# Expert rows scattered to DRAM while routing, against an inverse permutation and gathers in the expert loop

## The diff under test

`rows_dram` becomes 17 regions of 2176 rows, one for each expert and one for padding. As soon as a group is routed, TensorE counts its ranks (with the counts of the groups before), VectorE turns them into addresses `place_ids`, and GpSimd scatters each tile of rows six times (`dispatch`), once for each choice: 96 indirect DMAs in all. A row carries its own row number in one more column, and the loop's adding scatter takes its indices from there. Padding is stored behind the last row of every region. A small table (`list_tiles`) gives each slot tile its expert and its first row; SyncE loads that tile by a plain DMA from a register address into one of 8 buffers. The inverse permutation, the gather indices and the gathers are gone. GpSimd makes the low parts of the first 13 of 19 weight pieces before the first dispatch; VectorE makes the other 6, the low parts of the shared expert's hidden values, and all eight of W2.

```diff
-ROW = D + E
+ROW = D + E + 1
+REGION = N + P
+TPR = REGION // P
@@ sync: loads of the loop
+            def step(j, k, i, tile_rows):
+                if not isinstance(j, int) or j >= U:
+                    sp.wait_ge(scattered[k % R], (i * (U // R) + k // R - 1) * 16)
+                sp.dma_start(rows[:, k, :], rows_dram[bass.ds(tile_rows[k], P), :]).then_inc(gathered[k], 16)
+
+            sp.wait_ge(tiles_listed, 1)
+            sp.wait_ge(pads_stored, 16 * (3 + E))
+            for k in range(RB):
+                sp.wait_ge(dispatched[k], 16 * G * TOPK * len(range(k, NGRP, RB)))
+            slot_tiles(sp, step, lambda i: turn_rows(sp, i))
@@ tensor
+            def rank(g):
...
+                nc.tensor.matmul(rank_ps[g], ones[:, :], before[:, g:g + 1, :].to_broadcast([P, G + 1, E]),
+                                 start=True, stop=False)
+                nc.tensor.matmul(rank_ps[g][:, 0:G, :], tri[:, :], chosen[:, g * G:(g + 1) * G, :], start=False, stop=False)
...
-                for r in range(TOPK):
-                    end = nc.tensor.matmul(inverse_ps, hot_slot[:, t % HOT, :, r], hot_tile[:, t % HOT, :, r],
-                                           start=t == 0 and r == 0, stop=t == T - 1 and r == TOPK - 1)
@@ vector
+            def place(g):
...
+                dve.wait_ge(ranked, g + 1)
...
+                nc.vector.tensor_scalar(place_ids[:, g * G:(g + 1) * G, :], top_places[:, :, 0:TOPK], -1.0, None, ALU.add
+                                        ).then_inc(places_made, 1)
...
-                if not static or j + R < ST:
-                    ids(gather_ids, j + R, k % R, gather_ids_made)
...
-                    ids(scatter_ids, j - 2, k2, scatter_ids_made)
@@ gpsimd
+            def dispatch(g):
+
+                pool.wait_ge(places_made, g + 1)
+                no_wait_in_dma()
+                for t in range(G):
+                    for r in range(TOPK):
+                        nc.gpsimd.indirect_dma_start(
+                            out=rows_dram,
+                            out_offset=bass.IndirectOffsetOnAxis(ap=place_ids[:, g * G + t, r:r + 1], axis=0),
+                            in_=rows[:, row_tile(g, t), :], in_offset=None).then_inc(dispatched[g % RB], 16)
...
+            for i in range(2, POOL_PIECES):
+                low_piece(pool, nc.gpsimd, i, low_made)
+            rstd(2)
+            for g in range(NGRP):
+                dispatch(g)
+
+
+            def step(j, k, i, nothing):
+                if not isinstance(j, int) or j >= 2:
+                    pool.wait_ge(scattered[(k - 2) % R], (i * (U // R) + (k - 2) // R + 1) * 16)
+                pool.wait_ge(c_y_made, j + 1)
                 no_wait_in_dma()
                 nc.gpsimd.indirect_dma_start(
-                    out=rows[:, k, :], out_offset=None, in_=rows_dram,
-                    in_offset=bass.IndirectOffsetOnAxis(ap=gather_ids[:, k:k + 1], axis=0)).then_inc(gathered[k], 16)
...
+                    out=sums[k % 2],
+                    out_offset=bass.IndirectOffsetOnAxis(ap=rows[:, k, D + E:ROW].bitcast(u32), axis=0),
+                    in_=y[:, k % R, :], in_offset=None, compute_op=ALU.add).then_inc(scattered[k % R], 16)
```

More of the change, by code:

```diff
@@ L82, in sparse_block @@
         gates_in, gate_tanh, half_tanh = sb("gates_in", [P, 2]), sb("gate_tanh", [P, 2]), sb("half_tanh", [P, 1])
-        rows = sb("rows", [P, G, ROW])
+        rows = sb("rows", [P, RB * G, ROW])
         xTh, xTl = sb("xTh", [P, KC * GT], f32r), sb("xTl", [P, KC * GT], f32r)
[L85 to L93, removed]
-        prefix = sb("prefix", [P, 2, 8 + E])
[L95 to L99, removed]
+        y, pad_tile = sb("y", [P, G, D]), sb("pad_tile", [P, ROW])
+        chosen, before = sb("chosen", [P, T, E], f16), sb("before", [P, NGRP, E], f16)
+        place_ids = sb("place_ids", [P, T, TOPK], u32)
+        tile_expert, tile_row = sb("tile_expert", [1, SW], i32), sb("tile_row", [1, SW], i32)
+        pad_row = sb("pad_row", [1, E], i32)
+        tri, ones = sb("tri", [P, P], f16), sb("ones", [P, P], f16)
+        base1 = sb("base1", [P, E])
+        places, top_places = sb("places", [P, 2, G, E]), sb("top_places", [P, G, 8])
+        earlier, count, tiles_of = sb("earlier", [P, E]), sb("count", [P, E]), sb("tiles_of", [P, E])
+        over = sb("over", [P, E, T])
+        prefix = sb("prefix", [P, 2, 8 + E])
+        passed = sb("passed", [P, 2, E])
+        table = sb("table", [P, 8])
         first = ExitStack()
@@ L211, in sparse_block @@
         s_down_done, s_out_made = sem("s_down_done"), sem("s_out_made")
[L213 to L217, removed]
+        before_made, ranked, places_made = sem("before_made"), sem("ranked"), sem("places_made")
+        pad_rows_made, table_made, table_turned, tiles_listed = (
+            sem("pad_rows_made"), sem("table_made"), sem("table_turned"), sem("tiles_listed"))
         vector_step, pool_step = sem("vector_step"), sem("pool_step")
-        gathered = [sem(f"gathered_{k}") for k in range(R)]
+        gathered = [sem(f"gathered_{k}") for k in range(U)]
         scattered = [sem(f"scattered_{k}") for k in range(R)]
@@ L237, in wait, with slot_tiles @@
                 eng.wait_ge(s, value)
[L239 to L247, removed]
+        def slot_tiles(eng, step, turn=None, drain=0):
             turn = turn or (lambda i: None)
-            experts = turn(0)
+            known = turn(0)
             for k in range(U):
-                step(k, k, 0, experts)
+                step(k, k, 0, known)
@@ L254, in slot_tiles @@
             last = ST // U
             with eng.Fori(1, last) as i:
-                experts = turn(i)
+                known = turn(i)
                 for k in range(U):
[L258 to L261, removed]
+                    step(i * U + k, k, i, known)
+            known = turn(last)
+            for k in range(ST - last * U + drain):
+                step(last * U + k, k, last, known)
@@ L263, in sparse_block, with turn_experts @@
         turns_made = [0]
-        def turn_experts(eng, i, before):
+        def turn_experts(eng, i, back):
             turns_made[0] += 1
-            regs = [eng.alloc_register(f"expert_{turns_made[0]}_{q}") for q in range(before + U)]
-            eng.load(regs, tile_expert[0:1, bass.ds(i * U - before, len(regs))])
-            return {q - before: bass.RuntimeValue.of_register_unchecked(reg, min_val=0, max_val=E - 1)
+            regs = [eng.alloc_register(f"expert_{turns_made[0]}_{q}") for q in range(back + U)]
+            eng.load(regs, tile_expert[0:1, bass.ds(i * U - back, len(regs))])
+            return {q - back: bass.RuntimeValue.of_register_unchecked(reg, min_val=0, max_val=E - 1)
@@ L289, in shared_low, with turn_rows @@
[L289 to L294, removed]
+        def turn_rows(eng, i):
+            turns_made[0] += 1
+            regs = [eng.alloc_register(f"row_{turns_made[0]}_{q}") for q in range(U)]
+            eng.load(regs, tile_row[0:1, bass.ds(i * U, U)])
+            return [bass.RuntimeValue.of_register_unchecked(reg, min_val=0, max_val=(E + 1) * REGION - P) for reg in regs]
@@ new lines, in x_tile, with row_tile, group_rows, all_lows_made @@
+        def x_tile(g, t):
+            return x_in[:, g % 2, t, :]
+        def row_tile(g, t):
+            return G * (g % RB) + t
+        def group_rows(g):
+            return slice(G * (g % RB), G * (g % RB) + G)
+        def all_lows_made(eng):
+            eng.wait_ge(low_made, POOL_PIECES)
+            eng.wait_ge(late_low_made, PIECES - POOL_PIECES)
+        def piece(i):
+            if i < 2:
+                return W1sh[:, i, :], W1sl[:, i, :], w1s[:, i, :], 2 * SI
+            if i == 2:
+                return tuple(w[:, :, :].rearrange("p c n -> p (c n)") for w in (W2sh, W2sl)) + (w2s[:, :], SC * D)
+            return tuple(w[:, i - 3, :, :].rearrange("p c n -> p (c n)") for w in (W1h, W1l)) + (w1[i - 3, :, :], W1C)
@@ L297, in _, with low_piece @@
+        def low_piece(eng, engine, i, made):
+            hi, lo, _, cols = piece(i)
+            eng.wait_ge(high_made, i + 1)
+            engine.tensor_tensor(lo, raw[:, i % RAW, 0:cols], hi.bitcast(f32), ALU.subtract).then_inc(made, 1)
         @block.sync
@@ L311, in load_ctx, with load_piece @@
                              ).then_inc(ctx_arrived, 16)
-            def load_piece(k, src, cols, made):
-                wait(sp, low_made, made)
-                sp.dma_start(raw[:, k, 0:cols], src).then_inc(raw_in[k], 16)
+            def load_piece(i):
+                before = i - RAW
+                if before >= POOL_PIECES:
+                    sp.wait_ge(late_low_made, before - POOL_PIECES + 1)
+                else:
+                    wait(sp, low_made, before + 1)
+                _, _, src, cols = piece(i)
+                sp.dma_start(raw[:, i % RAW, 0:cols], src).then_inc(raw_in[i % RAW], 16)
             def store_x2(g):
@@ L338, in second_weights, with store_pads, store_region_pads @@
```

(160 more changed lines are left out.)

383 lines of the change are left out of this document (165 added, 218 removed).

## The computation

```python
# x: (32, 64, 256); E = 16 experts, TOP_K = 6, I = 176, shared width 352
x = x + tanh(g_xattn) * xattn(layernorm(x), ctx, mask)
h = layernorm(x)                                  # 2048 rows of 256
probs = softmax(h @ gate_w.T)
weights, selected = top_k(probs, 6)               # not normalised
combine = zeros(2048, 16).at[rows, selected].add(weights)
moe = einsum('te,tei,ehi->th', combine, silu_and_mul(einsum('th,eoh->teo', h, w1)), w2)
shared = silu_and_mul(h @ shared_w1.T) @ shared_w2.T
x = x + tanh(g_ffn) * (moe + shared)
```

## The kernel as it stood

| what | value |
|---|---|
| median of 3 runs | 559.46 us (557.55 to 560.57) |
| profiled execution, its time / its span | 557.01 us / 555.2 us, granted TensorE clock 0.927 |
| busy us (share): PE, DVE, ACT, POOL | 403.9 (73%), 311.5 (56%), 222.9 (40%), 353.5 (64%) |
| gather of 128 rows, x111, median from issue to landing | 2.8 us |
| adding scatter of 128 rows, x111, median from issue to landing | 3.9 us (`sum_x`), 3.8 us (`sum_y`) |
| plain store of 512 KB to `rows_dram`, x4, the same | 3.2 us |
| rank counts of all tiles on TensorE (L527) | from 127.7 us |
| last scatter issued, last transfer of `part<-sum_y` begins | 532.0 us, 541.3 us |

### Its profile

One profiled execution on the slowest core, in us unless ns is written; L12 is line 12 of the kernel. 1 busy time (PEld: TensorE's weight loads), 2 busy tenths in 40 slices (PEclk: granted clock), 3 DMA queues, 4 the chain that ended last, 5 costly groups with the idle time before them and its releaser, 6 DMA issues.

```text
span 555.2 us, 9915 instructions
## 1 busy us (share of the span) xinstructions
PE 403.9 (73%) x2438; PEld 343.6 (62%) x2439; DVE 311.5 (56%) x1067; ACT 222.9 (40%) x588; POOL 353.5 (64%) x310
## 2 busy tenths in 40 slices
PE   2769898956885877777777777777777777777700
PEld 1548777855674766666666666666666666666600
DVE  6357977697995644544544545545545455445303
ACT  2324666352443443444444444444444444444300
POOL 0615563362423788888888888888888888888520
PEclk9966999888786999999999999999999999999855
DMA  8371754453031455555555555455555555554459
GB/s 269 86 226 51 236 150 149 153 153 86 1 117 41 90 81 88 88 81 89 84 84 88 81 86 89 78 87 88 79 86 88 81 87 85 82 87 84 58 122 360
DMA packets 45379, 59.66 MB, mean 107 GB/s; under 512 B 7052, under 2 KB 38158, under 8 KB 45360
## 3 DMA queue, kind: packets, MB, share of 16 engines
q0 software_dynamic: 21312, 30.02, 33.6%
q1 hardware_dynamic: 24048, 29.41, 16.8%
HBM read 35.94 MB, written 23.47 MB: 107 GB/s over the span
## 4 chain that ended last, share of the span: by engine, by line
DMA 28%; PE 27%; DVE 19%; issue 14%; ACT 6%; POOL 4%; DVEq 1%; SPq 1%; POOLq 0%
DMA rows<-rows_dram,gather_ids 24%; PE bank L412 5%; PE bank L414 5%; PE bank L413 4%; PE bank L606 4%; DVE gated L1155 3%; ACT gated L838 3%; DVE hTl L1168 2%; PE bank L573 2%; POOL rows L1259 2%; PE bank L433 2%; PE bank L465 2%; DMA part<-sum_y 1%; DMA sum_x<-y,scatter_ids 1%; DVE gather_ids L1005 1%
## 5 line engine op out<-in xcount | busy, mean ns | idle before, releaser
L1259 POOL DMA_INDIRECT rows<-rows_dram,gather_ids x111 | 109.8, 989 | 44.8 <-DVE scatter_ids L1005 30.1
L606 PE MATMUL bank<-const,rows 128*128 128x128 f32 x222 | 49.0, 303 | 84.5 <-DMA rows<-rows_dram,gather_ids 84.5
L1278 POOL DMA_INDIRECT sum_x<-y,scatter_ids x56 | 89.0, 1590 | 21.3 <-issue 18.0
L1278 POOL DMA_INDIRECT sum_y<-y,scatter_ids x55 | 87.3, 1587 | 18.4 <-issue 16.5
L1141 DVE TENSOR_TENSOR xTl<-bank,xTh 128x256 fp32r<-128x256 f32 x111 | 47.1, 424 | 90.9 <-ACT xTh L826 90.9
L606 PEld LDWEIGHTS bank<-const,rows 128*128 128x128 f32 x222 | 22.9, 142 | 106.3 <-DMA rows<-rows_dram,gather_ids 106.2
L412 PE MATMUL bank<-W1h,xTh 128*128 x222 | 83.5, 376 | 0.0
L826 ACT CAST xTh<-bank 128x256 fp32r<-128x256 f32 x111 | 41.4, 373 | 89.7 <-PE bank L606 89.6
L1155 DVE SCALAR_TENSOR_TENSOR gated<-gated,bank 128x176 f32<-128x176 f32 x111 | 37.4, 337 | 65.6 <-ACT gated L838 65.5
L414 PE MATMUL bank<-W1h,xTl 128*128 x222 | 72.2, 325 | 0.0
L413 PE MATMUL bank<-W1l,xTh 128*128 x222 | 72.2, 325 | 0.0
(11 more groups left out here) (157 smaller groups left out, 841.4 us busy)
## 6 DMA issues: line engine op xcount, KB each, us to landing
raw<-in_w SPq DMA_DIRECT2D x24, 352.0 KB, 4.9
x_in<-in_x SPq DMA_DIRECT2D x4, 512.0 KB, 4.2
ctxT_in<-in_ctx_t SPq DMA_DIRECT2D x4, 512.0 KB, 4.7
ctx_in<-in_ctx_n SPq DMA_DIRECT2D x4, 512.0 KB, 5.9
sum_x<-x_in SPq DMA_DIRECT2D x4, 512.0 KB, 4.2
rows_dram<-rows SPq DMA_DIRECT2D x4, 512.0 KB, 3.2
sum_y<-y SPq DMA_DIRECT2D x8, 256.0 KB, 2.2
part<-sum_x SPq DMA_DIRECT2D x4, 512.0 KB, 6.4
```

The source lines that it names most:

```text
L606: end = nc.tensor.transpose(gT_ps[:, k1 % 2, c * P:(c + 1) * P], rows[:, k1 % R, c * P:(c + 1) * P], identity)
L1259: nc.gpsimd.indirect_dma_start(out=rows[:, k, :], out_offset=None, in_=rows_dram, in_offset=bass.IndirectOffsetOnAxis(ap=gather_ids[:, k:k ...
L1278: nc.gpsimd.indirect_dma_start(out=sums[k3 % 2], out_offset=bass.IndirectOffsetOnAxis(ap=scatter_ids[:, k3:k3 + 1], axis=0), in_=y[:, k3, ...
```

## On the chip

New time over old: 0.919, so faster.

| what | before | after |
|---|---|---|
| median of 4 runs | 558.63 us (557.55 to 560.57) | 513.82 us (512.65 to 514.99) |
| span of the profiled execution | 555.2 us | 513.2 us |
| first load of the loop issued | 169.56 us | 202.14 us |
| loop over, first read of the sums issued | 535.93 us | 492.83 us |
| end | 555.2 us | 513.2 us |

The ratio after to before is 0.919, 95% interval 0.915 to 0.923: faster by 8.1%. The table cuts the two spans at the same places. Everything before the loop takes 32.6 us more, the loop 75.7 us less (366.4 to 290.7 us), the tail 1.1 us more; together 42.0 us less.

What follows compares the result with a forecast made beforehand. The prediction took GpSimd to limit the loop before the change and TensorE after it, with the dispatches setting the loop's start: 559.5 - 71 + 20 = 508 us, range 482 to 548 us.

Steps and rivals of the forecast that it cites:

- the tail: After the loop: the prediction took its time to stay as before.
- 111 x 0.64 = 71 us gained in the loop: In the loop: 111 tiles at 2.55 us each, where GpSimd had needed 3.19 us, gain 71 us.
- TensorE becomes the limit, at 2.55 us a tile: In the loop: TensorE's 2.42 us busy a tile and a little waiting make 2.55 us.
- the scatters would allow 2.3 us: In the loop: two scatters in flight, 3.9 us to landing and some 0.7 us to next issue, about 2.3 us a tile.
- A dispatch costs what a gather costs, 1.27 us: Before the loop, on GpSimd: 96 dispatches of 1.27 us, 122 us together, from near 65 to 187 us, landed near 190 us.
- The way to the other side: Before the loop: dispatches cost 1.89 us each, loop starts 78 us later, 566 us in all; slower by over 0.5%: 0.07.
- The dispatches set the start of the loop, 20 us later than before: Before the loop: the last dispatch lands near 190 us, so the first load comes some 20 us later than 169.6 us.
- The last group: Before the loop: routed only at about 130 us, but the queue of dispatches before it is longer than that.

## Review

### Why the prediction was right

The time was foreseen as 508 us in a range of 482 to 548 us; 513.8 us came. The main cause of the outcome is that GpSimd lost the gather of the loop. Before, GpSimd spent 0.99 us on the gather, 1.59 us on the scatter and twice 0.30 us between them for every one of 111 tiles, and had no other idle time: 3.17 us a tile. Afterwards the loop took 2.46 us a tile and was 75.7 us shorter. A kernel with unsorted rows and no dispatches took 494.9 us (one run) with SyncE's plain loads and 580.0 us with the same tiles gathered by GpSimd, whose indices cost VectorE nothing in the loop. So it is GpSimd's time per indirect DMA, and not the index work, that was paid.

That the sum came within 6 us is in part luck. In the profiled spans the start of the loop cost 12.6 us more than was reckoned (32.6 and not 20 us), the loop gained 4.7 us more (75.7 and not 71 us), and the tail, taken to stay as it was, cost 1.1 us more. The misses cancel in part.

**"111 x 0.64 = 71 us gained in the loop."** Right: 75.7 us.

**"TensorE becomes the limit, at 2.55 us a tile; the scatters would allow 2.3 us."** The size was right, the limit was only half right. TensorE was busy 93% of the time between 300 and 400 us, but a scatter waits for the landing of the one two before it, into the same sum, and that slowed the loop. It was reckoned as 3.9 us and 0.7 us for two tiles; the chain in the loop shows 3.9 and 1.2 us, which is 2.55 us a tile, in a loop whose mean is 2.46 us. With four sums in turn, so that a scatter waits only for the one four before it, the loop took 2.24 us a tile, the chain in its middle was TensorE's, and the kernel took 485.8 us. TensorE's time was set too high: its 2.42 us busy a tile were read from a loop in which it waited for rows. With four sums it was busy 2.16 us a tile with the same 16 instructions. In the chains, two transposes behind a pause take 0.41 us, without a pause 0.22 us.

**"A dispatch costs what a gather costs, 1.27 us; 96 of them run from 65 to 187 us, and the last has landed near 190 us."** The cost was right, the landing was not: 0.96 + 0.30 us for most, from 64.6 to 191.6 us, but the last took 7.4 us to landing and was there at 198.0 us. The way to the other side, 1.89 us for each as for the adding scatter, did not come.

**"The dispatches set the start of the loop, 20 us later than before."** This step failed in its size and in its path: the start came 32.6 us later, 4.1 us after the last dispatch had landed, and the chain of waits runs through another queue. Sixteen pad stores and five W2 pieces now stand one behind the other in SyncE's queue after the shared expert, and the shared expert itself is done 12.7 us later than before (171.6 and not 158.9 us); the prediction passed over both. Three things were taken away, the dispatches first and then the other two together, read at separate places of the trace. Without the dispatches the first load was issued 10.3 us earlier, though their landing had not been what it waited for last: the pads and W2 went through faster. Without the pads the way from the shared expert's last store to the first load fell from 21.6 to 8.7 us, 12.9 us. And the change had moved the low parts of the shared hidden values from GpSimd to VectorE, for which TensorE and ScalarE then waited 9.3 and 15.4 us between 62 and 153 us; with two of their three pieces back on GpSimd the shared expert was done 9.5 us earlier, in part perhaps by a higher granted clock (0.93 and not 0.83 between 60 and 100 us). 10.3, 12.9 and 9.5 us make 32.7 us.

This split holds only in the order in which things were taken away, and it does not make the dispatches a small cost. Two paths end close together: the dispatches at 198.0 us and SyncE's queue at 202.1 us. While both stand, shortening one gives back little. With the dispatches left in, W2 put ahead of the pads brought the first load only 1.1 us forward, and the kernel 6.0 us (507.8 us), because the last pad then took 8.0 us to land. Had only the queue been emptied, the start would still have had to wait for the last dispatch; no run has the dispatches without the pads and with the low parts on GpSimd.

The last group was taken to be routed at about 130 us, as before; its addresses came at 153.3 us. That did no harm to the dispatches, whose queue was longer still, as reckoned.

What is left open: why the kernel without dispatches also has a faster loop (2.39 us a tile) than the changed one. Its scatters add to rows in order, and its rows come from another place in DRAM; the two were not separated.

The Trainium skill, "DMA: Bandwidth & Descriptors", section "SWDGE vs HWDGE vs iDMA", says that accumulating in a DMA can only be issued from GpSimd. By that the adding scatters cannot follow the loads to SyncE; no run here tried it. The Trainium skill, "Perfetto Trace Analysis", section "DMA Instruction — SWDGE (GPSIMD)", says that the time shown on GpSimd ends when the descriptors are made, not when the data has moved. The trace agrees: the scatter at 373.80 us shows 1.56 us on GpSimd and landed after 3.93 us.

### What to carry to other kernels

Where every indirect DMA of a loop goes through GpSimd, count its time for each of them: rows sorted once, ahead of the loop, turn the gathers into plain loads from another queue. It paid here although the sorting takes nearly as many indirect DMAs (96) as the gathers it saves (111), because most of the 96 ran under the attention and routing of the groups, where GpSimd had time. After such a change reckon the next limit from its chain, time to landing and time to the next issue over the number of tiles they serve, and not from busy time alone. And list all that has to be over when the loop starts, on every path: what stands in one queue in program order (here pads and weights) can hold the start longer than the new work does, and when two paths end close together, shortening one of them shows little.

### What the runs showed of the hardware

- A scatter of 128 rows of 1092 bytes to DRAM mostly cost GpSimd 0.96 us (mean 1.01 us), as much as a gather of rows of 1088 bytes (0.99 us); with addition it cost 1.54 to 1.59 us for rows of 1024 bytes. At least 0.30 us lay between two of them in every row shown.
- The adding scatter took a median of 3.8 to 4.0 us from issue to landing, with two sums and with four. With four sums the scatters stood 2.0 to 2.1 us apart, so only two were in flight there as well; what more in flight would cost, no run shows.
- Pads and W2 pieces that went through SyncE's queue while the dispatches ran landed late together: behind the pads, with the dispatches, a W2 piece of 352 KB took 13.28 us and the one before it (issue to ScalarE's conversion) 12.3 us. Behind the pads without the dispatches that one took 6.4 us, and with the dispatches but ahead of the pads 5.2 us. A pad tile of 136.5 KB took 8.00 us behind W2 and the other pads, and the plain load of the same size in the loop 2.4 us.
